# Two encoders of a recommendation tower: Strassen's seven products in two phases per layer, both batch halves in one weight pass

## The chip, the cores and the metric

The kernel runs on one core of one Trainium2 chip. The metric is the device time of one execution in microseconds; of several runs the median is given.

## What is computed

`r_x` is 1024 x 2048, weights are fp32. Only the parts that matter here:

```python
def enc(W1, b1, g, be, W2, b2):                      # W1, W2: 2048 x 2048
    h = gelu(layernorm(x @ W1.T + b1) * g + be)
    return (h @ W2.T + b2).reshape(B, 4, 512)
sr, si = enc(er...), enc(ei...)                      # real and imaginary part
... # complex attention over 4 positions, 8 heads, then a superposition
h = relu(concatenate([z, x]) @ W_top1 + b_top1)      # W_top1: 2560 x 512
... # two more layers
```

The product of `x` with the lower 2048 rows of `W_top1` is made together with the encoders ("top"). So the first stage, `encoders`, holds five products with the 1024 columns of `x` or `h`: four of 2048 x 2048, one of 2048 x 512.

## The kernel before

A matrix product in fp32 is made of three products: each operand is split into a high part (rounded to the PE's 32-bit format, fp32r) and a low part (the rest), and high x high, high x low and low x high are summed in PSUM.

The batch is cut in two halves of 512 columns; the program runs through all weights once per half. A half has 17 groups of 512 output rows: 4 for layer 1 of the real encoder (0 to 3), the top product (4), 4 for layer 1 of the imaginary one (5 to 8), and 4 each for the second layers (9 to 12, 13 to 16). A group has 8 slots. In a slot SP loads 512 KB of weights into one of two `w_raw` buffers (L177), ACT writes the high part (L246), DVE the low part (L311), and PE makes 4 row blocks x 2 depth blocks x 3 = 24 matmuls of 128x128 by 128x512 (L422). ACT's split waits until PE has left the buffer, PE waits for the low part.

The results stay on the chip. ACT drains layer 1 into `z` (L238). GpSimd adds the rows' sums into `colsum` (L369), PE averages them over partitions with one matmul (L400); DVE subtracts the mean (L323), ACT squares (L262), GpSimd sums the squares, DVE takes the reciprocal of the root (L327), GpSimd multiplies (L388), ACT applies gelu (L270) and makes `h_hi` (L274), DVE `h_lo` (L331). This work is spread by hand over the slots of later groups (`norm1`, `norm2`), so that PE has other products meanwhile. Layer 2's results are split by ACT (L230) and DVE (L342) and sent to memory by SP (L171), from where the next stage, `attention`, loads them as `s_in` (L544). `x` for a half is loaded into `z` and split (L206, L300). Consecutive groups of one kind are a loop on each engine, and so are the halves.

## Time and profile before

| | |
|---|---|
| median of 3 runs (lowest, highest) | 3098.91 us (3093.95, 3100.48) |
| the profiled execution | 3103.7 us, its span 3101.9 us |
| PE busy | 2831.6 us, 91% |
| DVE busy | 1640.2 us, 53% |
| ACT busy | 988.0 us, 32% |
| POOL (GpSimd) busy | 1176.5 us, 38% |
| granted PE clock, mean | 0.959 |
| moved by DMA | 357.19 MB, 115 GB/s |

Busy PE is not PE at its peak: matmuls overlap in the records (389 ns each, though they follow one another at a shorter distance). The distance between two matmuls, or between two slots, is the better reading. SP, PE, DVE, ACT and POOL each run their own instructions in order and wait on one another by semaphores; "idle before" in a row is the time that the engine stood, and the name behind the arrow is what ended it.

### The profile page before, as it was taken

Reading aid. Unit: us, or ns where it says so; the run is one execution under the profiler, and the core shown is the slowest. Engines: PE = TensorE matmul, PEld = TensorE weight load, DVE = VectorE, ACT = ScalarE, POOL = GpSimd, SP = SyncE. Lnnn points to the kernel's source line nnn. Section 1 sums busy time; section 2 is a strip of 40 time slices with the busy share of each in tenths; the row PEclk is TensorE's granted clock in tenths of the full one; section 3 lists DMA queues with packets and bytes.
Section 4 is the critical chain, followed back from the end, with each engine's and each line's share of the span. In section 5 each row is a group of like instructions: output and inputs, shape, how many; then the busy total and the mean of one; then the engine's idle time right before and its main releaser. Section 6 shows DMA issues by size and latency. Waiting matters only on the chain. (4 is left out here: it accounts for less than half of the span.)

```text
span 3101.9 us, 33751 instructions
## 1 busy us (share of the span) xinstructions
PE 2831.6 (91%) x12304; PEld 2306.1 (74%) x12304; DVE 1640.2 (53%) x1435; ACT 988.0 (32%) x1284; POOL 1176.5 (38%) x589
## 2 busy tenths in 40 slices
PE   7999999999899999999989999959999699995497
PEld 6877878778787787877868888748887487774374
DVE  3236233642223623354227999988557358888425
ACT  3235232532223523343222222313332233332324
POOL 0125120300002502130006777756666467787200
PEclk9999999999999999999989999969999899997698
DMA  3223224354322232435443333516664633331300
GB/s 143 95 88 102 95 88 156 136 177 152 114 95 88 97 100 88 153 117 199 152 134 89 89 89 89 166 48 184 179 178 129 200 97 95 99 99 51 129 27 1
DMA packets 359043, 357.19 MB, mean 115 GB/s; under 512 B 22243, under 2 KB 293491, under 8 KB 357237
## 3 DMA queue, kind: packets, MB, share of 16 engines
q1 hardware_dynamic: 280356, 314.34, 31.4%
q10 hardware_dynamic: 77488, 40.90, 4.9%
q8 instruction: 85, 1.39, 0.2%
q0 software_dynamic: 1056, 0.08, 0.1%
q14 instruction: 58, 0.47, 0.1%
HBM read 281.84 MB, written 73.40 MB: 115 GB/s over the span
## 5 line engine op out<-in xcount | busy, mean ns | idle before, releaser
L311 DVE TENSOR_TENSOR w_lo<-w_raw,w_hi 128x1024 fp32r<-128x1024 f32 x272 | 374.5, 1377 | 847.3 <-ACT w_hi L246 846.6
L246 ACT ACTIVATE w_hi<-w_raw 128x1024 fp32r<-128x1024 f32 x272 | 287.4, 1057 | 778.8 <-PE acc L422 778.7
L422 PE MATMUL acc<-moving_hi,w_hi 128*128 128x512 f32 x1152 | 455.4, 395 | 44.0 <-DVE w_lo L311 43.5
L422 PE MATMUL acc<-moving_hi,w_lo 128*128 128x512 f32 x1152 | 451.5, 392 | 0.0
L422 PE MATMUL acc<-moving_lo,w_hi 128*128 128x512 f32 x1152 | 451.4, 392 | 0.0
L927 POOL TENSOR_TENSOR qkv_prod<-q,k 128x2048 f32<-128x2048 f32 x64 | 295.9, 4626 | 338.6 <-ACT k L589 247.9
L422 PE MATMUL acc<-h_hi,w_hi 128*128 128x512 f32 x1024 | 403.4, 394 | 21.2 <-DVE w_lo L311 20.0
L682 PE MATMUL qkv_ps<-moving_hi,s_in 128*128 128x512 f32 x1280 | 400.7, 394 | 17.8 <-DMA s_in<-encoded 17.8
L422 PE MATMUL acc<-h_lo,w_hi 128*128 128x512 f32 x1024 | 400.1, 391 | 0.0
L422 PE MATMUL acc<-h_hi,w_lo 128*128 128x512 f32 x1024 | 399.7, 390 | 0.0
L369 POOL TENSOR_TENSOR colsum<-colsum,z 128x512 f32<-128x512 f32 x64 | 82.6, 1291 | 775.9 <-ACT z L238 767.4
L682 PEld LDWEIGHTS qkv_ps<-moving_hi,s_in 128*128 128x128 f32 x1280 | 242.1, 189 | 73.2 <-DMA s_in<-encoded 19.1
L422 PEld LDWEIGHTS acc<-moving_hi,w_hi 128*128 128x128 f32 x1152 | 218.5, 190 | 97.0 <-issue 29.2
L1165 PE MATMUL ri_ps<-int_w_hi,a_in 128*128 128x512 f32 x768 | 243.6, 399 | 26.4 <-DVE int_w_lo L1201 18.8
L422 PEld LDWEIGHTS acc<-moving_lo,w_hi 128*128 128x128 f32 x1152 | 218.6, 190 | 45.8 <-issue 0.7
L422 PEld LDWEIGHTS acc<-moving_hi,w_lo 128*128 128x128 f32 x1152 | 218.1, 189 | 45.8
L682 PE MATMUL qkv_ps<-moving_lo,s_in 128*128 128x512 f32 x640 | 251.6, 393 | 0.0
L422 PEld LDWEIGHTS acc<-h_hi,w_hi 128*128 128x128 f32 x1024 | 192.8, 188 | 69.2 <-DVE w_lo L311 22.2
L422 PEld LDWEIGHTS acc<-h_hi,w_lo 128*128 128x128 f32 x1024 | 193.1, 189 | 40.6
L422 PEld LDWEIGHTS acc<-h_lo,w_hi 128*128 128x128 f32 x1024 | 193.0, 189 | 40.4 <-issue 1.0
L388 POOL TENSOR_TENSOR z<-z,rstd 128x512 f32 x64 | 113.0, 1803 | 224.9 <-DVE rstd L327 224.9
L1165 PEld LDWEIGHTS ri_ps<-int_w_hi,a_in 128*128 128x128 f32 x768 | 146.9, 193 | 57.6 <-DVE int_w_lo L1201 19.2
(187 smaller groups left out, 4495.3 us busy)
## 6 DMA issues: line engine op xcount, KB each, us to landing
w_raw<-in_w_stream SPq DMA_DIRECT2D x274, 512.0 KB, 3.3
s_in<-encoded SPq DMA_DIRECT2D x512, 128.0 KB, 2.5
attended<-attn_staged ACTq DMA_DIRECT2D x128, 256.0 KB, 2.9
a_in<-attended SPq DMA_DIRECT2D x256, 128.0 KB, 2.2
encoded<-staged SPq DMA_DIRECT2D x48, 512.0 KB, 3.8
z<-in_x_stream SPq DMA_DIRECT2D x12, 1024.0 KB, 8.1
encoded<-squares SPq DMA_DIRECT2D x16, 512.0 KB, 3.8
ri<-in_w_int SPq DMA_DIRECT2D x6, 1024.0 KB, 7.4
```

Source lines behind the costliest of these rows:

```text
L246: nc.scalar.activation(w_hi[:, u, :, :], w_raw[:, u, :, :], ACT.Copy).then_inc(hi_ready, 1)
L311: nc.vector.tensor_tensor(w_lo[:, u, :, :], w_raw[:, u, :, :], w_hi[:, u, :, :].bitcast(F32), ALU.subtract).then_inc(lo_ready, 1)
L369: nc.gpsimd.tensor_tensor(colsum[:, :], colsum[:, :], src, ALU.add).then_inc(summed, 1)
L388: nc.gpsimd.tensor_tensor(z[:, bass.ds(i, 1), :], z[:, bass.ds(i, 1), :], rstd[:, :].unsqueeze(1), ALU.mult).then_inc(scaled, 1)
L422: last = nc.tensor.matmul(acc[:, c, :], a[:, s % 2, kk, c * P:(c + 1) * P], b[:, k, :], start=(k == 0 and n == 0), stop=(k == KT - 1 and n ...
L682: last = nc.tensor.matmul(ps[:, g % BANKS, :], s_in[:, x % RING, c, a, :], weights[w][:, c, :], start=start and i == 0, stop=stop and i == ...
L927: nc.gpsimd.tensor_tensor(prod[:, e, :, :], q_slot(t, n)[:, e:e + 1, :].broadcast_to([P, N, D]), k[:, t % 2, e, :, :], ALU.mult).then_inc( ...
L1165: last = nc.tensor.matmul(out, a[:, cc, x, :], w[:, m, 2 * cp + cc, :], start=first and k == 0, stop=final and k == 5)
```

## The change

`encoders` is written anew; `attention` and what follows stay as they are. Each product is cut into 2 x 2 blocks (two row blocks of 256 outputs per group, two depth halves, two batch halves) and made with Strassen's seven products. `W_OF` and `X_OF` say which weight blocks and which operand blocks a product needs: one block, or the sum or difference of two. A product has 1024 of depth, 256 rows and 512 columns; it is worked in two halves, called subs here (`q`), of 24 matmuls each.

A layer has two phases. In the first, every group makes products 5, 3 and 6; one result block of 256 rows x 512 columns is then complete, and two partial blocks go to memory (`part`). In the second, every group makes 1, 4, 7 and 2, with the partial blocks loaded again. The groups of the two first layers and the top share the first two phases (54 and 72 subs); the second layers have two phases each (24, 32, 24, 32): 238 subs in all. The program is written out, without loops. Both batch halves are in each product.

The operand blocks of a phase lie in four slots, each of two parts (`q`) of 1024 KB, as high and low part. A part is loaded (one or two blocks, into the room of its later high and low part), summed by GpSimd in two instructions (`sum_op`) if it has two blocks, split by ACT and DVE. When a phase ends, the slots are filled anew behind the last use of the old content (`formed_at`). Weights go through four buffers rather than two, with one or two loads per sub, GpSimd's sum (`sum_w`), ACT's and DVE's split. DVE adds the products into `enc_stage` (`drain`: 16 operations a group, 0 for product 5, 2 each for 3, 6, 4, 7, and 4 each for 1 and 2), and adds layer 1's blocks to the column sums. ACT sends the finished blocks to memory (`z`).

For the normalisation the rows of `z` come back from memory through a ring of 9 (`load_ln`): once to be centred (DVE), squared (ACT) and summed (GpSimd), and once more to be centred, scaled (DVE), put through gelu and sent to memory as `h` (ACT). `LN_BASE` and `ln_at` say at which sub: the first encoder has 2 rows per sub from sub 90, squares in the first 16 subs and gelu in the next 16; the second has 4 rows in 3 subs from sub 130. The semaphores are now the encoders' own, cleared at the end with a barrier of all engines.

```diff
-def encoders(nc, sem, dram, w_stream, x_stream, enc_cols, x_hi, x_lo):
+def encoders(nc, dram, w_stream, x_stream, enc_cols, moving_hi, moving_lo, base):
...
+    KT, BH, KS = IN // P, BATCH // 2, 4
+    ADD, SUB = ALU.add, ALU.subtract
+    W_OF = {1: ((0, 0), (1, 1), ADD), 2: ((1, 0), (1, 1), ADD), 3: ((0, 0),), 4: ((1, 1),),
+            5: ((0, 0), (0, 1), ADD), 6: ((1, 0), (0, 0), SUB), 7: ((0, 1), (1, 1), SUB)}
+    X_OF = {1: ((0, 0), (1, 1), ADD), 2: ((0, 0),), 3: ((0, 1), (1, 1), SUB), 4: ((1, 0), (0, 0), SUB),
+            5: ((1, 1),), 6: ((0, 0), (0, 1), ADD), 7: ((1, 0), (1, 1), ADD)}
+    FIRST, SECOND = (5, 3, 6), (1, 4, 7, 2)
+    TOP_GROUP, L1_GROUPS, GROUPS = 4, 9, 17
+    PHASES = ((0, 9, FIRST, None), (0, 9, SECOND, None), (9, 4, FIRST, 0), (9, 4, SECOND, 0), (13, 4, FIRST, 1), (13, 4, SECOND, 1))
...
+    def last_use(o, q):
+        f, i, p = OPS[o]
+        return T0[f + 1] - 2 * len(PHASES[f][2]) + 2 * i + q
+    def formed_at(o, q):
+        if o < 3:
+            return max(0, 2 * o + q - 1)
+        if o == 3:
+            return 36 + q
+        return last_use(o - 4, q) + (12 if o in (10, 17) else 6)
...
+    LN, LN_RING = 64, 9
+    LN_BASE = (90, 130)
+    def ln_at(x):
+        e, i = divmod(x, LN)
+        return LN_BASE[e] + (3 * i // 4 if e else i // 2)
...
+            def load_w(t):
+                if t >= KS:
+                    sp.wait_ge(w_used, t - KS + 1)
+                g = STEPS[t // 2][1]
+                for to, (r, k) in zip((w_a, w_b), w_parts(t)[:2]):
+                    sp.dma_start(to[:, t % KS, :, :], w_stream[((g * 2 + r) * 2 + k) * 2 + t % 2, :, :, :]
+                                 ).then_inc(w_landed[t % KS], 16)
...
+            def load_op(o, q):
+                if o >= 4:
+                    sp.wait_ge(w_used, last_use(o - 4, q) + 1)
...
+                    rows = x_stream if e is None else dram["h"][e]
+                    source = [rows[b * 4 + k * 2 + q, :, :, :] for k, b in x_parts(o)[:2]]
+                for hi, src in enumerate(source):
+                    sp.dma_start(op_slot(o, q, hi, raw=True), src).then_inc(op_landed[2 * (o % 4) + q], 16)
...
+            def load_ln(x):
+                e, rows, half, c = ln_of(x)
...
+                y = x - LN_RING
+                if y >= 0:
+                    if ln_of(y)[1]:
+                        sp.wait_ge(ln_moved[x % LN_RING], 16 * moves(x))
+                    else:
+                        sp.wait_ge(sq_added, squares_before(y + 1) + (y % 16 == 0))
+                sp.dma_start(ring[:, x % LN_RING, :], dram["z"][e, c, half, :, :]).then_inc(ln_moved[x % LN_RING], 16)
...
+            for t in range(SUBS + 2):
+                if t + 3 < SUBS:
+                    load_w(t + 3)
+                for o, q in loads(t):
+                    load_op(o, q)
+                if t + 2 < SUBS and (t + 2) % 2 == 0:
+                    f, g, p, o, n = STEPS[(t + 2) // 2]
+                    if p == 1:
+                        load_parts(n)
+                for x in ln_tasks(t + 1):
+                    load_ln(x)
...
+            def op_hi(o, q):
+                if len(x_parts(o)) == 3:
+                    act.wait_ge(op_summed, 2 * op_sums(o, q) + 2)
+                else:
+                    landed_op(act, o, q)
+                nc.scalar.activation(op_slot(o, q, 1), op_slot(o, q, 0, raw=True), ACT.Copy).then_inc(op_hi_made, 1)
...
+            def split_w(t):
+                if len(w_parts(t)) == 3:
+                    act.wait_ge(w_summed, w_sums(t) + 1)
+                else:
+                    act.wait_ge(w_landed[t % KS], 16 * w_loads(t))
+                    if t >= KS:
+                        act.wait_ge(w_used, t - KS + 1)
+                nc.scalar.activation(w_hi[:, t % KS, :, :], w_a[:, t % KS, :, :], ACT.Copy).then_inc(w_hi_made, 1)
...
+            def op_lo(o, q):
+                dve.wait_ge(op_hi_made, 2 * o + q + 1)
+                nc.vector.tensor_tensor(op_slot(o, q, 0), op_slot(o, q, 0, raw=True), op_slot(o, q, 1).bitcast(F32),
+                                        SUB).then_inc(op_lo_made, 1)
+            def split_w(t):
+                dve.wait_ge(w_hi_made, t + 1)
+                nc.vector.tensor_tensor(w_lo[:, t % KS, :, :], w_a[:, t % KS, :, :], w_hi[:, t % KS, :, :].bitcast(F32),
+                                        SUB).then_inc(w_lo_made, 1)
...
+            def drain(step):
+                f, g, p, o, n = STEPS[step]
+                I = [i for i, x in enumerate(STEPS) if x[4] == n]
+                for j in range(2):
+                    ps, e11, e22, third = bank(step, j), unit(n, 0, j), unit(n, 1, j), unit(n, 2, j)
+                    acc_made(step, j)
+                    if p == 3:
+                        wait_unit(dve, n, 2, j)
+                        dve.wait_ge(copied, COPIED[step] + j + 1)
+                        nc.vector.scalar_tensor_tensor(third, ps, bias(g, j, 0), e11, ADD, ADD).then_inc(drained, 1)
...
+                    elif p == 1:
+                        uses = sum(STEPS[last_step(m)][2] == 2 for m in range(n % 2, n + 1, 2))
+                        dve.wait_ge(part_landed[n % 2], 64 * uses)
+                        nc.vector.tensor_tensor(e11, ps, e11, SUB).then_inc(drained, 1)
+                        nc.vector.scalar_tensor_tensor(e22, ps, bias(g, j, 1), e22, ADD, ADD).then_inc(drained, 1)
...
+            def sum_w(t):
+                parts = w_parts(t)
+                if len(parts) < 3:
+                    return
+                pool.wait_ge(w_landed[t % KS], 16 * w_loads(t))
+                if t >= KS:
+                    pool.wait_ge(w_used, t - KS + 1)
+                into = w_a[:, t % KS, :, :]
+                nc.gpsimd.tensor_tensor(into, into, w_b[:, t % KS, :, :], parts[2]).then_inc(w_summed, 1)
...
+            def sum_op(o, q):
+                parts = x_parts(o)
+                if len(parts) < 3:
+                    return
+                landed_op(pool, o, q)
+                if o >= 4:
+                    pool.wait_ge(w_used, last_use(o - 4, q) + 1)
+                a, b = op_slot(o, q, 0, raw=True), op_slot(o, q, 1, raw=True)
+                for u in range(2):
+                    nc.gpsimd.tensor_tensor(a[:, 2 * u:2 * u + 2, :], a[:, 2 * u:2 * u + 2, :], b[:, 2 * u:2 * u + 2, :],
...
+            for t in range(SUBS):
+                sum_w(t)
+                for o, q in forms(t):
+                    sum_op(o, q)
+                for x in ln_tasks(t - 4):
+                    if not ln_of(x)[1]:
+                        add_square(x)
...
+            for t in range(SUBS):
+                step, q = t // 2, t % 2
+                f, g, p, o, n = STEPS[step]
+                if g == PHASES[f][0]:
+                    pe.wait_ge(op_lo_made, 2 * o + q + 1)
+                pe.wait_ge(w_lo_made, t + 1)
+                a_hi, a_lo = w_hi[:, t % KS, :, :], w_lo[:, t % KS, :, :]
+                b_hi, b_lo = op_slot(o, q, 1), op_slot(o, q, 0)
+                for j in range(2):
+                    if q == 0:
+                        free(step, j)
+                    for k in range(4):
+                        for i, (a, b) in enumerate(((a_hi, b_hi), (a_hi, b_lo), (a_lo, b_hi))):
+                            last = nc.tensor.matmul(bank(step, j), a[:, k, j * P:(j + 1) * P], b[:, k, :],
+                                                    start=q == 0 and k == 0 and i == 0, stop=q == 1 and k == 3 and i == 2)
+                    if q and j == 0:
+                        last.then_inc(made, 1)
+                last.then_inc(w_used, 1)
+                for e in range(2):
+                    if t == LN_BASE[e] - 1:
+                        pe.wait_ge(colsummed, COLSUMS[last_step(9 + (3, 8)[e]) + 1])
+                        if e:
+                            pe.wait_ge(centred, LN)
+                        statistic(mean_of(1), e, 1), statistic(mean_of(0), e, 0)
...
+    nc.clear_and_free_semaphores(owned)
+    nc.all_engine_barrier()
...
+    def quarters(w, rows):
+        groups = w.shape[1] // (rows * 256)
+        return w.reshape(2, 2, 4, P, rows, groups, 256).transpose(5, 4, 0, 1, 3, 2, 6).reshape(-1, P, 4, 256)
```

The order of GpSimd's work at the first phase change. Before, GpSimd only had column sums and the scaling of `z`, each in a loop (the rows around one scaling loop, some register rows left out; `rstd` is the reciprocal of the deviation):

```order
L388 ISA [waits rstd_made]
L388 TENSOR_TENSOR z<-z,rstd 128x512
L386 COMPARE_AND_BRANCH
L365 TENSOR_TENSOR colsum<-zeros 128x512 [waits stats_made]
L376 ISA
L368 ISA [waits drained]
L369 ISA [waits summed]
L369 TENSOR_TENSOR colsum<-colsum,z 128x512
```

Now, `enc_w_a` being a weight sum and `op_a` the sum of an operand part, GpSimd has, from sub 54's weights on (of the four operand parts the second instruction is shown once):

```order
L609 TENSOR_TENSOR enc_w_a<-enc_w_a,enc_w_b 128x1024 [waits w_used,w_landed2]
L620 TENSOR_TENSOR op_a_52<-op_a_52,op_b_50 128x1024 [waits w_used,op_landed0]
L620 TENSOR_TENSOR op_a_52<-op_a_52,op_b_50 128x1024
L609 TENSOR_TENSOR enc_w_a<-enc_w_a,enc_w_b 128x1024 [waits w_used,w_landed3]
L620 TENSOR_TENSOR op_a_52<-op_a_52,op_b_50 128x1024 [waits w_used,op_landed1]
L620 TENSOR_TENSOR op_a_51<-op_a_51,op_b_49 128x1024 [waits w_used,op_landed2]
L620 TENSOR_TENSOR op_a_51<-op_a_51,op_b_49 128x1024 [waits w_used,op_landed3]
L609 TENSOR_TENSOR enc_w_a<-enc_w_a,enc_w_b 128x1024 [waits w_used,w_landed2]
L609 TENSOR_TENSOR enc_w_a<-enc_w_a,enc_w_b 128x1024 [waits w_used,w_landed3]
```

The sums of sub 54 and 55 have operand sums between and behind them, and the sum for sub 58 stands behind all eight operand instructions.

DVE before, in a group with normalisation (`norm1`), where three centrings follow each weight split:

```order
L311 TENSOR_TENSOR w_lo<-w_raw,w_hi 128x1024 [waits w_hi_ready]
L321 ISA
L323 TENSOR_TENSOR z<-z,stat 128x512 [waits stats_made]
L323 TENSOR_TENSOR z<-z,stat 128x512 x2
L311 TENSOR_TENSOR w_lo<-w_raw,w_hi 128x1024 [waits w_hi_ready]
L323 TENSOR_TENSOR z<-z,stat 128x512 x3
```

Now at the same first phase change, `spare_lo` and `moving_lo` being low parts of operands, `enc_w_lo` of weights (L507 is the drain of product 6):

```order
L486 TENSOR_TENSOR enc_w_lo<-enc_w_a,enc_w_hi 128x1024 [waits w_hi_made]
L481 TENSOR_TENSOR spare_lo<-op_a_52,spare_hi 128x2048 [waits op_hi_made]
L507 TENSOR_TENSOR enc_stage<-enc_stage,acc 128x512 [waits acc_copied,acc_made]
L507 TENSOR_TENSOR enc_stage<-enc_stage,acc 128x512 [waits acc_copied,w_used]
L486 TENSOR_TENSOR enc_w_lo<-enc_w_a,enc_w_hi 128x1024 [waits w_hi_made]
L481 TENSOR_TENSOR moving_lo<-op_a_51,moving_hi 128x2048 [waits op_hi_made]
```

Low parts of operands now stand between the low parts of weights, and drains that wait for PE (`acc_made`, `w_used`) between them.

## Rows read from the trace of the kernel before

**Rows 1.** Stages: window; us, then each engine's busy us (count), granted clock, DMA share, GB/s.

```profile
20.00:230.00 210.00, 206.55 (x899) 169.62 (x900) 58.43 (x50) 55.28 (x63) 33.88 (x27) 1.00 0.29 94
...
20.00:1574.00 1554.00, 1508.56 (x6544) 1233.92 (x6544) 569.62 (x475) 518.65 (x618) 295.28 (x199) 0.99 0.35 120
1587.00:2435.00 848.00, 790.93 (x3520) 646.70 (x3520) 637.36 (x545) 226.82 (x366) 530.88 (x128) 0.96 0.44 123
2435.00:3102.00 667.00, 531.90 (x2240) 425.31 (x2240) 421.17 (x405) 227.74 (x291) 349.14 (x257) 0.89 0.28 87
```

**Rows 2.** Timeline of ACT in group 10: start, us, engine, line, operation, idle before.

```profile
488.49 1.06 ACT L246 ACTIVATE w_hi<-w_raw 128x1024 fp32r<-128x1024 f32 x1 [4.38 <-PE acc L422]
...
510.25 1.06 ACT L246 ACTIVATE w_hi<-w_raw 128x1024 fp32r<-128x1024 f32 x1 [4.38 <-PE acc L422]
```

**Rows 3.** Timeline of ACT and PE at the start.

```profile
5.98 1.91 ACT L206 ACTIVATE moving_hi<-z 128x2048 fp32r<-128x2048 f32 x1 [3.94 <-DMA z<-in_x_stream]
...
13.43 1.91 ACT L206 ACTIVATE moving_hi<-z 128x2048 fp32r<-128x2048 f32 x1 [0.58 <-DMA z<-in_x_stream]
...
27.42 1.06 ACT L246 ACTIVATE w_hi<-w_raw 128x1024 fp32r<-128x1024 f32 x1 [7.69 <-PE acc L422]
...
20.27 0.79 PE L422 MATMUL acc<-moving_hi,w_hi 128*128 128x512 f32 x1 [20.27 <-DVE w_lo L311]
```

**Rows 4.** Timeline of PE and SP from the encoders to attention.

```profile
1573.38 0.39 PE L422 MATMUL acc<-h_hi,w_lo 128*128 128x512 f32 x1
...
1579.10 0.36 SPq L538 DMA_DIRECT2D qkv_prod<-in_bias_rows  x1
...
1586.83 1.22 PE L682 MATMUL qkv_ps<-moving_hi,s_in 128*128 128x512 f32 x2 [13.05 <-DMA s_in<-encoded]
```

**Rows 5.** Waits of the encoders' matmuls and weight loads: us, times, longest.

```profile
PE acc L422 <- DVE w_lo L311: 63.6, 26, 20.3
...
PEld acc L422 <- issue: 36.2, 18, 20.3
```

**Rows 6.** Lines one by one: count, ns of one (min/median/max), first and last start, form.

```profile
L400 PE MATMUL stat<-colsum,mean_w x16: 590/590/591, 206.7 to 1352.1; 128*128 128x512 f32 x16
...
L1330 POOL TENSOR_TENSOR ri<-ri x16: 2332/2366/2405, 2550.4 to 2889.1; 128x1024 f32<-128x1024 f32 x16
...
L311 DVE TENSOR_TENSOR w_lo<-w_raw,w_hi x272: 1160/1226/2323, 18.8 to 1564.0; 128x1024 fp32r<-128x1024 f32 x136
...
L342 DVE SCALAR_TENSOR_TENSOR staged<-acc,enc_columns,staged x48: 743/751/753, 474.7 to 1575.0; 128x512 fp32r<-128x512 f32 x48
...
L300 DVE TENSOR_TENSOR moving_lo<-z,moving_hi x12: 2291/2292/2293, 7.9 to 1467.9; 128x2048 fp32r<-128x2048 f32 x12
...
L369 POOL TENSOR_TENSOR colsum<-colsum,z x64: 1285/1292/1305, 62.5 to 1210.8; 128x512 f32<-128x512 f32 x64
...
L327 DVE RECIPROCAL rstd<-rstd x4: 3353/3353/3354, 253.0 to 1353.4; 128x512 f32<-128x512 f32 x4
```

**Rows 7.** DMA of the first 60 us in 40 slices, and issues: count, size, us to landing.

```profile
GB/s 0 93 410 431 426 426 410 437 407 415 85 0 0 0 292 243 164 0 0 0 115 235 0 0 229 131 0 35 314 0 0 169 180 0 3 314 33 0 60 289
...
w_raw<-in_w_stream SPq DMA_DIRECT2D x274, 512.0 KB, 3.3
...
pair_dots<-in_w_int SPq DMA_DIRECT2D x1, 1024.0 KB, 13.9
```

**Rows 8.** Lines one by one, as in 6; then VectorE and GpSimd in attention (timeline).

```profile
L331 DVE TENSOR_TENSOR h_lo<-z,h_hi x64: 680/1651/1783, 261.3 to 1404.9; 128x512 fp32r<-128x512 f32 x64
...
L388 POOL TENSOR_TENSOR z<-z,rstd x64: 1292/1740/2277, 256.6 to 1383.0; 128x512 f32 x64
...
L323 DVE TENSOR_TENSOR z<-z,stat x64: 671/676/689, 207.8 to 1252.6; 128x512 f32<-128x512 f32 x64
...
2404.43 3.63 POOL L940 TENSOR_TENSOR qkv_prod<-v_odd,w_soft 128x2048 f32<-128x2048 f32 x1 [1.96 <-DVE v_mixed L892]
...
2405.53 3.61 DVE L885 TENSOR_TENSOR qkv_prod<-qkv_prod 128x1024 f32<-128x1024 f32 x1
```

More of the change, by code:

```diff
@@ new lines, in bank, with unit, colsum, mean_of @@
+        def bank(step, j):
+            return acc[:, step % 2 * 2 + j, :]
+        def unit(n, kind, j):
+            return stage[:, buffer(n, kind, j), :]
+        def colsum(e, half):
+            return (sum_r, sum_i)[e][:, half, :]
+        def mean_of(half):
+            return stat[:, 1 - half, :]
+        def var_of(half):
+            return stat[:, 3 - half, :]
+        def bias(g, j, r):
+            if layer(g) == "top":
+                return zero[:, :]
+            c = chunk(g, j, r)
+            return cols[:, encoder(g), 0 if layer(g) == "l1" else 3, c:c + 1]
@@ L173, in group @@
-            def group(half, g, before):
-                for s in range(SLOTS):
-                    sp.wait_ge(lo_ready, pair(half, g, s) + 3)
-                    sp.dma_start(w_raw[:, s % 2, :, :], w_stream[g * SLOTS + s + 2, :, :, :]).then_inc(raw_landed[s % 2], 16)
-                    if s == 0 and before in ("top", "s2"):
-                        out(half, g - 1)
-                    if isinstance(g, int) and g == G_X and s < X_PARTS:
-                        sp.wait_ge(hlo_ready, half * 32 + 32)
-                        load_x((half + 1) * X_PARTS + s, s)
@@ L185, in _ @@
-            with nc.sync.Fori(0, HALVES) as half:
-                def run(first, last):
-                    before = kind(first - 1) if first else None
-                    if first == last:
-                        group(half, first, before)
-                    else:
-                        with nc.sync.Fori(first, last + 1) as g:
-                            group(half, g, before)
-                schedule(run)
-                out(half, GROUPS - 1)
-            for b in range(3):
-                sp.wait_ge(sent[b], 16 * (HALF_SENDS[b] * HALVES + 1))
@@ L346, in what @@
-            def what(g):
-                return {0: "s1", 9: "s2r", 13: "s2i"}[max(b for b in (0, 9, 13) if b <= g)]
-            with nc.vector.Fori(0, HALVES) as half:
-                def run(first, last):
-                    before = what(first - 1) if first else None
-                    if first == last:
-                        group(half, first, before)
-                    else:
-                        with nc.vector.Fori(first, last + 1) as g:
-                            group(half, g, before)
-                schedule(run)
-                drain(half, GROUPS - 1, "s2i")
+            nc.vector.memset(zero[:, :], 0.0).then_inc(consts, 1)
@@ L430, in _, with statistic @@
-            with nc.tensor.Fori(0, HALVES) as half:
-                def run(first, last):
-                    moving = (x_hi, x_lo) if first < G_S2R else (h_hi, h_lo)
-                    if first == last:
-                        group(half, first, moving)
-                    else:
-                        with nc.tensor.Fori(first, last + 1) as g:
-                            group(half, g, moving)
-                schedule(run)
+            def statistic(into, e, half):
+                nc.tensor.matmul(into, mean_w[:, :], colsum(e, half), start=True, stop=True).then_inc(stats_made, 1)
@@ L1702, in lay_out @@
     out = {
[L1703 removed]
+        "w_stream": w_stream,
         "x_stream": np.concatenate([x_parts.transpose(3, 0, 2, 1, 4).reshape(-1, P, 4, 512),
```

650 lines of the change are left out of this document (387 added, 263 removed).

## Prediction

> **What bounds the kernel now.** I read the stages first [rows 1]. From 20 to 1574 us the encoders run: TensorE is busy 1508.56 of 1554 us at a granted clock of 0.99, VectorE 570, ScalarE 519, GpSimd 295. The two later stages (848 and 667 us) run code that the change leaves alone. So only the first stage counts, and there TensorE is the bound. Next the pitch [rows 2]: ScalarE splits a weight pair as soon as TensorE has left one, and these splits stand (510.25 - 488.49)/4 = 5.44 us apart. One slot is 24 matmuls, so 227 ns each, and 2 halves x 17 groups x 8 slots = 272 slots make 1479.7 us. TensorE starts at 20.27 [rows 3] and ends at about 1573.8 [rows 4]: 1553.5 us, 73.8 above that. The waits [rows 5] name most of it: 63.6 us for split weights, of which 20.3 are the start, so 43.3; and 36.2 us of "issue" with the same 20.3 in it, so 15.9 us at loop jumps. The rest is 16 statistics matmuls (9.4 us) and a slow first slot (27.42 - 20.27 = 7.15 us).
>
> **The multiply.** Seven products of half the rows, columns and depth replace eight. I call half a product a sub: 24 matmuls of the same shape, so 5.44 us. 17 groups x 7 x 2 = 238 subs make 1294.7 us, 185.0 less. The program is written out, so the 15.9 us of jumps go. Eight statistics stay: 8 x 0.59 = 4.7 us [rows 6].
>
> **What must keep up.** Each sub needs 1 or 2 weight loads, in 5 of 7 products a GpSimd sum of 128x1024, ScalarE's high part (1.06), VectorE's low part (1.23). The nearest row for the sum is a 128x1024 addition on GpSimd, 2.37 us in the median, 2.33 at least; I take 2.33 [rows 6]. Four weight buffers stand where two stood, so in a quiet stretch a sub's weights are asked for 16.3 us ahead and are ready 3.3 + 2.33 + 1.06 + 1.23 = 7.9 us later [rows 2, 6, 7]. I cost this at nothing; what hides it is that lead of 8.4 us. The drains are 16 VectorE operations of 0.68 to 0.75 us per group, 0.8 us a sub, also hidden, and so are the sends.
>
> **GpSimd and VectorE take turns.** The low part of h, with both inputs in SBUF, takes 0.68 us alone and 1.65 in the median, when GpSimd scales z beside it; that scaling goes from 1.29 to 1.74. In attention a VectorE operation starts at 2405.53 while GpSimd's runs until 2408.06 and ends at 2409.14, 1.08 later: it stood still meanwhile. Centring, with one input in PSUM, stays within 0.671 and 0.689 [rows 8]. So I add GpSimd's sums, VectorE's splits, additions to the column sums and low parts up as if on one door, and leave the drains out.
>
> **Five phase changes.** At each, new operand parts must be loaded, summed, split. Take the first; zero is the end of sub 50. In front of sub 54's weights, since the end of sub 48 (-10.9), 7 units of 1024 KB are asked for; the four x loads landed 2.48 us apart [rows 3], so they need 17.4, land at 6.5, and with some 1.5 us of latency at 8.0. From there the door is never free: 12 sums x 2.33 (sub 54, 55, 58, 59; four operand parts of two sums each) + 5 weight splits x 1.23 + 4 operand splits x 2.29 = 43.4 us, so sub 58's weights are ready at 51.4. Without a wait it would start at 16.3 + 4 x 5.44 = 38.1. Loss 13.3 us; five times, 66.5. The lower bound is zero: GpSimd's sums alone, 11 x 2.33, end at 33.6, and 2.3 us of splits still meet 38.1. I take the upper end, since each splitter stands behind the sum that it waits for, in order. At the third change five subs carry squares too, 1.33 x 1.29 each: 8.6 us.
>
> **Normalisation of the first encoder.** It runs over 32 subs at two rows each. While squares are summed, eight subs need the door for 8 x 1.23 + 6 x 0.68 + 6 x 2.33 + 16 x 1.29 = 48.5 us against 43.5: 10 us over 16 subs, of which the lead hides some. In the next 16, VectorE has 9.8 (splits) + 8.6 (drains) + 4.1 (column sums) + 32 x 0.68 = 44.3 us per 43.5, some 5 us of turns, and two reciprocals of 3.35 [rows 6]. I take 8 us for each half, 16; bounds 0 and 35. SP loads rows behind the rows' sends and the weights stand behind those loads in its queue, so lateness reaches TensorE. The second encoder has 1.33 rows a sub and no column sums (28 of 32.6 us at the door): nothing.
>
> **Start.** Before sub 5 can run, 15 units must land, at 2.48 each after 3.5: 40.7 us. Then come two operand sums, one weight sum, their splits and the turns, 14.4 us: sub 5 starts at 55.1 and ends at 60.6, 28.0 more than six subs. Without turns it is 23.9.
>
> **End.** Now 5.3 us pass from TensorE's last matmul to the first load of attention, and 7.7 more to its first matmul [rows 4]. Afterwards four drains, two pairs of high parts through a ring of two and the sends come first, about 10 us, and a clearing of semaphores with a barrier: +6 us (bounds 0 and 12).
>
> **Sum.** 28.0 + 1294.7 + 4.7 + 66.5 + 8.6 + 16, and 5 for a lower clock behind these stalls (attention, with its short stalls, has 0.96 [rows 1]): TensorE leaves the encoders at 1423.5 rather than 1573.8. 150.3 less 6 is 144 us. Against the profiled execution (3103.7: 3101.9 of span, 1.8 around it) that is 2960; it lies 4.8 above the median of the three runs, so **2955**.
>
> **DMA.** The tightest stretch is the second half of the first normalisation: per eight subs 14 weight loads of 0.524 MB, 4 partial results and 6 results of 0.262, 16 rows in and 16 out: 18.3 MB in 43.5 us, 421 GB/s. The start showed 410 to 437 [rows 7], which just carries it. The page "DMA: Bandwidth & Descriptors" of the Trainium skill (Specifications) gives about 358 GB/s as the limit for HBM per core. The trace's start runs above it for over 10 us, so I keep the row. By the page, the sum below for a slow DMA would be 3006 us, as an estimate.
>
> **Rivals.**
> - Turns cost nothing, as when each side finds the door free: phase changes and normalisation hidden, start 23.9. TensorE ends at 1323, the gain is 244, the time **2855**. For it: VectorE and GpSimd each stand idle for more than half of the stage [rows 1]. Against it: the medians in [rows 8]. 15%.
> - DMA is the bound in the dense stretches. Quiet weight loads move 94 GB/s at a share of 0.29 [rows 1], 324 at full share. At 324 the first normalisation's second half takes 421/324 of 87 us (+26), the second encoder's, 394 GB/s over 131 us, +28, each phase change 7 units x 0.76 (+27 for five), the start +11: 92 us more, **3047**. Part of it is likelier than all. Against it: the start's 410 to 437. 20%.
> - Slower than before: the four weight buffers turn too slowly. Before is matched if a sub takes (1567.8 - 32.7)/238 = 6.45 us, four of them 25.8, less 5.44 of use: 20.4 us to refill a buffer. Sum, both splits and a turn on each side are 2.33 + 1.06 + 1.23 + 2.33 + 1.23 = 8.2, so it decides at a landing time of 12.2 us. Weights land in 3.3 now, but the slowest of the queued 1024 KB loads took 13.9 [rows 7]; with that a sub takes 6.88 and the time is **3202**. For it: phase changes and row loads share the queues. Against it: outside them weights and results need 230 GB/s, half of what the start moved. 5%.
>
> **How the numbers follow.** The forecast has 60% (2900 to 3000), the rivals 15, 20 and 5. The range leaves out the slower case, the far half of the second rival and much of the first: 2870 to 3035. Faster by over 0.2% (6 us, about what a measurement of this kernel can tell) are the first three cases, 95%; within it 1%; slower 4%.
>
> **What would show it.** Right: 5712 matmuls 227 ns apart in long runs without gaps; TensorE waiting for low parts in five clusters of 10 to 20 us at the phase changes, ending with a weight split behind a GpSimd sum; low parts above 1.23 us; encoders over at about 1424. Wrong: gaps that end in a landing weight or row (the DMA rival), gaps all through the phases (the slower one), or no clusters (the first). A pitch other than 227 ns would undo the first term.

## The result and the profile after

The changed kernel takes **3065.7 us** (median of 4 runs, 3061.1 to 3075.3) against 3098.9 (4 runs, 3094.0 to 3100.5): ratio 0.990, 95% interval 0.9872 to 0.9927. The forecast of 2955 had the sign right and a gain of 144 us where 33 came, so that over three quarters of it are missing; the range ended at 3035. The execution profiled took 3075.3 (span 3073.2), the longest of the four; the forecast for it was 2960.

The stages of the kernel after, in the form of [rows 1] (window; us, then the busy us of PE, PEld, DVE, ACT and POOL with counts, granted clock, DMA share, GB/s):

```profile
20.00:1537.00 1517.00, 1366.39 (x5712) 1107.63 (x5711) 933.85 (x864) 517.75 (x582) 736.31 (x288) 0.95 0.77 279
50.00:312.00 262.00, 249.80 (x1077) 205.36 (x1076) 107.45 (x93) 70.84 (x79) 93.47 (x36) 0.97 0.61 211
312.00:337.00 25.00, 25.00 (x112) 20.71 (x111) 5.00 (x5) 5.35 (x7) 5.11 (x3) 1.00 0.94 366
337.00:385.00 48.00, 32.57 (x121) 25.18 (x120) 40.58 (x20) 19.68 (x15) 43.31 (x14) 0.84 0.72 280
385.00:545.00 160.00, 160.00 (x704) 132.41 (x704) 89.55 (x100) 34.06 (x35) 50.54 (x21) 1.00 0.67 229
...
1561.00:2410.00 849.00, 788.96 (x3520) 645.14 (x3519) 636.63 (x545) 226.58 (x364) 531.75 (x129) 0.96 0.44 123
2410.00:3073.00 663.00, 530.77 (x2240) 424.71 (x2240) 421.23 (x405) 227.88 (x291) 346.06 (x256) 0.89 0.28 86
```

The two later stages are as before. In a quiet stretch (385 to 545) TensorE has no gap: 704 matmuls in 160 us, 227 ns each. The line of the first phase change (337 to 385) shows the trouble: TensorE busy 32.57 of 48 us at a clock of 0.84, GpSimd busy nearly all of it. The waits of the encoders, where [rows 5] had 63.6 and 36.2 us:

```profile
POOL enc_w_a L609 <- DMA enc_w_b<-in_w_stream: 750.5, 132, 19.9
ACT enc_w_hi L341 <- POOL enc_w_a L609: 481.2, 138, 10.2
DVE enc_w_lo L486 <- ACT enc_w_hi L341: 376.1, 121, 10.0
PE acc L673 <- DVE enc_w_lo L486: 144.5, 39, 14.6
PEld acc L673 <- issue: 121.0, 38, 14.5
...
DVE ln_ring L559 <- DMA ln_ring<-enc_z: 80.2, 29, 7.6
```

TensorE waits for low parts, VectorE for high parts, ScalarE for sums, GpSimd for loads. To place it, I took the start of all 5712 matmuls and summed what lies beyond 227 ns from one to the next: **225.4 us**, of it 160.1 in 47 stretches of over 0.7 us, nearly all of them waits, and 65.3 in shorter ones, most of it matmuls at half clock behind the waits. (7.1 us of the whole are the statistics' own matmuls.) By place (a slot is a sub, counted from 0): start 20.2 (beside the first matmul at 14.6); the five phase changes 21.4, 29.8, 32.8, 31.0 and 19.9; the three early operands (slots 35, 134 and 192) 10.8, 17.4 and 10.7; the first normalisation 25.3, the second 6.0.

The first phase change on GpSimd and VectorE (start, us, engine, line, operation, count). Zero, where slot 50 ends and slot 51 starts, is at 323.5:

```profile
336.67 2.39 POOL L609 TENSOR_TENSOR enc_w_a<-enc_w_a,enc_w_b 128x1024 f32<-128x1024 f32 x1 [5.08 <-DMA enc_w_b<-in_w_stream]
339.01 5.67 POOL L620 TENSOR_TENSOR op_a<-op_a,op_b 128x1024 f32<-128x1024 f32 x2
344.64 2.40 POOL L609 TENSOR_TENSOR enc_w_a<-enc_w_a,enc_w_b 128x1024 f32<-128x1024 f32 x1
346.99 20.98 POOL L620 TENSOR_TENSOR op_a<-op_a,op_b 128x1024 f32<-128x1024 f32 x6
367.93 7.76 POOL L609 TENSOR_TENSOR enc_w_a<-enc_w_a,enc_w_b 128x1024 f32<-128x1024 f32 x2
376.32 3.78 POOL L609 TENSOR_TENSOR enc_w_a<-enc_w_a,enc_w_b 128x1024 f32<-128x1024 f32 x1 [0.63 <-DMA enc_w_b<-in_w_stream]
```

```profile
349.11 5.58 DVE L552 TENSOR_TENSOR colsum_i<-colsum_i,enc_stage 128x512 f32<-128x512 f32 x2
354.62 3.38 DVE L486 TENSOR_TENSOR enc_w_lo<-enc_w_a,enc_w_hi 128x1024 fp32r<-128x1024 f32 x1
357.92 4.45 DVE L481 TENSOR_TENSOR spare_lo<-op_a,spare_hi 128x2048 fp32r<-128x2048 f32 x1
...
373.35 4.49 DVE L481 TENSOR_TENSOR moving_lo<-op_a,moving_hi 128x2048 fp32r<-128x2048 f32 x1
377.76 0.68 DVE L511 TENSOR_TENSOR enc_stage<-acc,enc_stage 128x512 f32<-128x512 f32 x1
...
379.62 0.74 DVE L512 SCALAR_TENSOR_TENSOR enc_stage<-acc,enc_columns,enc_stage 128x512 f32<-128x512 f32 x1
380.28 1.21 DVE L486 TENSOR_TENSOR enc_w_lo<-enc_w_a,enc_w_hi 128x1024 fp32r<-128x1024 f32 x1
```

Slot 54's weights land at 336.6, 13.1 after zero. From there until its sum for slot 60 ends at 380.1 GpSimd has only one gap (0.63 us), and slot 58's low part is ready at 381.5: **44.8 us**, where the forecast's sum of turns was 43.4. A sum takes 2.39 us with VectorE quiet and 3.5 beside it; two column sums, of 0.69 each in the median, take 5.58. TensorE in the same stretch (idle before in brackets):

```profile
342.56 0.77 PE L673 MATMUL acc<-spare_hi,enc_w_hi 128*128 128x512 f32 x1 [2.57 <-issue]
343.12 0.63 PE L673 MATMUL acc<-spare_lo,enc_w_hi 128*128 128x512 f32 x1
343.55 0.63 PE L673 MATMUL acc<-spare_hi,enc_w_lo 128*128 128x512 f32 x1
...
345.84 0.39 PE L673 MATMUL acc<-spare_hi,enc_w_lo 128*128 128x512 f32 x1
346.07 0.40 PE L673 MATMUL acc<-spare_hi,enc_w_hi 128*128 128x512 f32 x1
...
358.14 0.77 PE L673 MATMUL acc<-spare_hi,enc_w_hi 128*128 128x512 f32 x1 [8.50 <-DVE enc_w_lo L486]
381.59 0.47 PE L673 MATMUL acc<-moving_hi,enc_w_hi 128*128 128x512 f32 x1 [2.31 <-DVE enc_w_lo L486]
```

Slot 58 starts 58.1 after zero instead of 38.1. Behind the wait of 2.57 us matmuls start 0.43 apart for 3 us, then 0.23; the granted clock is 0.51 from 342 to 345 and 1.00 from 385 on. The loads between 318 and 345 (size, median us to landing; in that time 410 GB/s):

```profile
op_a<-in_x_stream SPq DMA_DIRECT2D x5, 1024.0 KB, 16.6
op_b<-in_x_stream SPq DMA_DIRECT2D x3, 1024.0 KB, 16.2
enc_w_a<-in_w_stream SPq DMA_DIRECT2D x5, 512.0 KB, 12.5
```

### The profile page after: what moved, and what is told of

Read it like the earlier page. It is cut to its first block and busy times, and to the rows that moved or that the text cites. A ratio compares the mean times of both kernels' runs of the same rounds, so it can differ in the third digit from the quotient of the medians.

```text
span 3073.2 us, 31279 instructions
## 1 busy us (share of the span) xinstructions
PE 2692.1 (88%) x11488; PEld 2182.3 (71%) x11488; DVE 2009.7 (65%) x1831; ACT 985.3 (32%) x1248; POOL 1623.2 (53%) x679
## 3 DMA queue, kind: packets, MB, share of 16 engines
q10 hardware_dynamic: 125296, 127.96, 12.6%
## 5 line engine op out<-in xcount | busy, mean ns | idle before, releaser
L609 POOL TENSOR_TENSOR enc_w_a<-enc_w_a,enc_w_b 128x1024 f32<-128x1024 f32 x170 | 450.0, 2648 | 773.6 <-DMA enc_w_b<-in_w_stream 750.5
L486 DVE TENSOR_TENSOR enc_w_lo<-enc_w_a,enc_w_hi 128x1024 fp32r<-128x1024 f32 x238 | 359.1, 1510 | 386.5 <-ACT enc_w_hi L341 376.1
L673 PE MATMUL acc<-spare_hi,enc_w_hi 128*128 128x512 f32 x944 | 386.1, 409 | 97.7 <-DVE enc_w_lo L486 86.4
L673 PE MATMUL acc<-moving_hi,enc_w_hi 128*128 128x512 f32 x960 | 387.5, 404 | 67.5 <-DVE enc_w_lo L486 58.1
L341 ACT ACTIVATE enc_w_hi<-enc_w_a 128x1024 fp32r<-128x1024 f32 x238 | 252.1, 1060 | 598.5 <-POOL enc_w_a L609 481.2
L673 PE MATMUL acc<-moving_lo,enc_w_hi 128*128 128x512 f32 x960 | 382.5, 398 | 0.0
L673 PE MATMUL acc<-moving_hi,enc_w_lo 128*128 128x512 f32 x960 | 381.1, 397 | 0.0
L673 PE MATMUL acc<-spare_lo,enc_w_hi 128*128 128x512 f32 x944 | 380.6, 403 | 0.0
L673 PE MATMUL acc<-spare_hi,enc_w_lo 128*128 128x512 f32 x944 | 379.0, 401 | 0.0
L936 PEld LDWEIGHTS qkv_ps<-moving_hi,s_in 128*128 128x128 f32 x1280 | 241.4, 189 | 83.2 <-DMA s_in<-encoded 29.2
L673 PEld LDWEIGHTS acc<-spare_lo,enc_w_hi 128*128 128x128 f32 x944 | 186.2, 197 | 38.9 <-issue 0.2
L620 POOL TENSOR_TENSOR op_a<-op_a,op_b 128x1024 f32<-128x1024 f32 x60 | 197.7, 3319 | 4.1 <-DMA op_b<-in_x_stream 4.1
```

Of the source, the lines that this page charges most:

```text
L341: nc.scalar.activation(w_hi[:, t % KS, :, :], w_a[:, t % KS, :, :], ACT.Copy).then_inc(w_hi_made, 1)
L486: nc.vector.tensor_tensor(w_lo[:, t % KS, :, :], w_a[:, t % KS, :, :], w_hi[:, t % KS, :, :].bitcast(F32), SUB).then_inc(w_lo_made, 1)
L609: nc.gpsimd.tensor_tensor(into, into, w_b[:, t % KS, :, :], parts[2]).then_inc(w_summed, 1)
L620: nc.gpsimd.tensor_tensor(a[:, 2 * u:2 * u + 2, :], a[:, 2 * u:2 * u + 2, :], b[:, 2 * u:2 * u + 2, :], parts[2]).then_inc(op_summed, 1)
L673: last = nc.tensor.matmul(bank(step, j), a[:, k, j * P:(j + 1) * P], b[:, k, :], start=q == 0 and k == 0 and i == 0, stop=q == 1 and k == ...
L936: last = nc.tensor.matmul(ps[:, g % BANKS, :], s_in[:, x % RING, c, a, :], weights[w][:, c, :], start=start and i == 0, stop=stop and i == ...
```

## The experiments

Theories: **turns** (GpSimd's sums and VectorE's splits pass one at a time, as through one door, and what stands at it is more than I counted) and **memory** (loads land late). The table gives the time of each kernel (e11: median of five runs, the others one run; the changed kernel's own runs differ by 14 us), and the us that its slots lose, worked out from matmul starts as above. The losses of the changed kernel are those of its profiled execution, 3075.3, so they are some 10 us too many beside its 3065.7. Changes 2 and 3 stand for slots 123 to 130 and 145 to 159, which in the changed kernel hold 1.8 us each of the statistics' matmuls.

| Kernel | time | start | early operands | changes 1 to 5 | both normalisations | all |
|---|---|---|---|---|---|---|
| changed | 3065.7 | 20.2 | 38.9 | 21.4, 29.8, 32.8, 31.0, 19.9 | 31.3 | 225.4 |
| e1 tiny sums | 2934.0 | 7.4 | 0 | 7.2, 10.3, 22.0, 12.6, 8.7 | 18.6 | 87.6 |
| e2 no second loads | 2937.2 | 9.7 | 6.7 | 6.2, 13.0, 18.7, 15.7, 6.4 | 14.5 | 90.9 |
| e4 neither | 2867.3 | 1.8 | 0 | 0, 1.7, 4.5, 7.3, 0 | 10.6 | 25.9 |
| e8 second loads once | 3006.7 | 20.2 | 23.9 | 13.2, 22.1, 24.8, 21.2, 12.0 | 21.7 | 160.1 |
| e9 tiny splits | 2959.8 | 11.5 | 16.4 | 8.1, 19.9, 17.5, 15.6, 8.6 | 13.2 | 112.1 |
| e7 tiny operand sums | 2981.6 | 10.4 | 11.1 | 9.9, 16.9, 25.2, 17.8, 13.4 | 25.2 | 130.2 |
| e5 spread | 3030.7 | 19.2 | 4.7 | 19.0, 32.7, 32.4, 29.8, 19.2 | 19.6 | 177.4 |
| e12 rows apart | 3052.9 | 19.8 | 38.9 | 20.5, 28.7, 20.2, 21.7, 19.3 | 33.6 | 203.2 |
| e3 sums on VectorE | 2985.9 | 11.2 | 19.0 | 9.3, 18.1, 29.2, 19.1, 10.9 | 21.1 | 139.3 |
| e6 e3 and e5 | 2964.2 | 11.2 | 0.3 | 9.0, 15.6, 30.9, 18.7, 10.3 | 19.6 | 116.7 |
| e11 e3, e5, e12 | 2957.9 | 11.2 | 4.3 | 10.1, 18.0, 15.4, 9.9, 10.5 | 31.0 | 112.2 |

**Sums or loads (e1, e2, e4).** e1 cuts both sums to 128x8 (the weights' is shown first); e2 (shown second, for the weights) drops the second loads and adds a tile to itself; e4 does both.

```diff
-                nc.gpsimd.tensor_tensor(into, into, w_b[:, t % KS, :, :], parts[2]).then_inc(w_summed, 1)
+                nc.gpsimd.tensor_tensor(into[:, 0, 0:8], into[:, 0, 0:8], w_b[:, t % KS, 0, 0:8], parts[2]).then_inc(w_summed, 1)
```

```diff
-                nc.gpsimd.tensor_tensor(into, into, w_b[:, t % KS, :, :], parts[2]).then_inc(w_summed, 1)
+                nc.gpsimd.tensor_tensor(into, into, into, parts[2]).then_inc(w_summed, 1)
...
-                for to, (r, k) in zip((w_a, w_b), w_parts(t)[:2]):
+                for to, (r, k) in zip((w_a, w_b), w_parts(t)[:1]):
```

> Leaves out all but 128x8 elements of each of GpSimd's sums of weights and of operands (every load and every wait stays). Two theories for why TensorE leaves the encoders at 1536.8 us rather than at the predicted 1423.5. Turns (GpSimd's sums and VectorE's splits share one door, and the sums hold it longer than I costed): most of the 243 us beyond 238 slots goes, TensorE leaves at 1360 to 1400, time 2890 to 2930 us. Memory (the loads of both parts land late because the DMA queues are full): nothing of that changes, TensorE leaves at 1510 to 1537, time 3040 to 3066.

> Leaves out the load of the second part of each summed weight and operand; GpSimd adds (or subtracts) the first part and itself, so as many sums of the same size. Turns: only the late landing at the five phase changes and at the start goes (about 5 us each, 10 at the start): TensorE leaves at about 1500, time about 3030 us. Memory: it leaves at 1400 to 1430, time 2930 to 2960.

> Both together: no second loads and sums of 128x8 elements. By either theory what is left is the start (about 20 us), the statistics and little else: TensorE leaves at 1330 to 1350, time 2860 to 2880 us. If it leaves after 1370, a third cause (normalisation rows, the clock) holds over 20 us of the excess.

Each alone gives some 130 us (3065.7 to 2934.0 and 2937.2), both together 198, not 260. Landing and sums are one chain against one budget: what either saves beyond the loss is worth nothing. So e1 and e2 refute neither theory, though e1 lies 4 above the span of turns and e2 within that of memory. e4 leaves the encoders at 1332.6, within its 1330 to 1350: no third cause of 20 us is left. e2 also mixes two effects: a sum of a tile with itself took 1.89 us where VectorE was quiet.

**Loads alone (e8).** The second part is loaded for the first buffers only; later sums read the stale buffer, so they still read two tiles (shown for the weights' count and sum).

```diff
-        return sum(len(w_parts(x)[:2]) for x in range(t % KS, t + 1, KS))
+        return sum(len(w_parts(x)[:2 if x < KS else 1]) for x in range(t % KS, t + 1, KS))
...
+                other = w_b[:, t % KS, :, :] if t < KS else w_hi[:, t % KS, :, :].bitcast(F32)
+                nc.gpsimd.tensor_tensor(into, into, other, parts[2]).then_inc(w_summed, 1)
```

> As in the run without second loads, but the first four operands and weight buffers are loaded in both parts, and later sums read the first part and what the buffer of the second still holds (stale, wrong values), so that each sum still reads two tiles; a sum of a tile with itself took 1.89 us rather than 2.40 where VectorE was idle, which had mixed two effects in that run (129 us gained). Turns: the door stays as long as in the changed kernel; with half as much to land, the landing after the phase change moves from 13 to 6 or 7 us, so 6 us go at each of five phase changes, the early operands stay, some 5 to 10 go in the first normalisation: 3015 to 3035 us. Memory: most of the 129 us comes again: 2940 to 2970. The start keeps its loads in both.

3006.7: 59 us, more than the turns theory allowed, less than the 96 that memory asked for at least. Slot 54's sum on GpSimd and slot 58's start in e8's timeline (zero is at 319.8):

```profile
326.06 2.38 POOL L610 TENSOR_TENSOR enc_w_a<-enc_w_a,enc_w_hi 128x1024 f32<-128x1024 f32 x1 [5.31 <-DMA enc_w_a<-in_w_stream]
```

```profile
371.10 0.47 PE L674 MATMUL acc<-moving_hi,enc_w_hi 128*128 128x512 f32 x1 [2.31 <-DVE enc_w_lo L486]
```

The weights land 6.3 after zero instead of 13.1, and slot 58 starts at 51.3 instead of 58.1. The door stays at 45 us; what lands 6.8 earlier ends 6.8 earlier.

**The door (e9, e7).** In e9 VectorE splits 128x8 (shown for the weights, the operands' alike) and TensorE multiplies the high parts three times; in e7 the operand sums alone are 128x8.

```diff
-                nc.vector.tensor_tensor(w_lo[:, t % KS, :, :], w_a[:, t % KS, :, :], w_hi[:, t % KS, :, :].bitcast(F32),
+                nc.vector.tensor_tensor(w_lo[:, t % KS, 0, 0:8], w_a[:, t % KS, 0, 0:8], w_hi[:, t % KS, 0, 0:8].bitcast(F32),
...
-                    for i, (a, b) in enumerate(((a_hi, b_hi), (a_hi, b_lo), (a_lo, b_hi))):
+                    for i, (a, b) in enumerate(((a_hi, b_hi), (a_hi, b_hi), (a_hi, b_hi))):
```

> VectorE forms only 128x8 elements of each low part in the encoders, and TensorE multiplies the high parts three times instead (as many matmuls and weight loads of the same shape); GpSimd's sums and all loads stay. Turns: the door loses 5 x 1.23 + 4 x 2.29 us per phase change and GpSimd's sums fall to 2.40 us: landing 13.1 + 12 x 2.40 + 2 = 44 us against 38, 6 us lost per change rather than 20 to 33, the early operands lose 0 to 3: TensorE leaves at 1420 to 1450, time 2950 to 2980 us. Rival (GpSimd is slow by itself or by the DMA beside it, VectorE's splits cost it nothing): sums stay at 2.65 and 3.3, time 3040 to 3066.

> Leaves out all but 128x8 elements of the operand sums alone (60 of the 230 sums); weight sums, loads and waits stay. Turns as queued at the phase changes: 8 x 3.5 = 28 of the 44.8 us between the landing and slot 58's weights go, so the phase changes lose 0 to 5 us each and the early operands nothing: most of the 132 us that the tiny sums gave comes back, time 2940 to 2965. Rival (the 170 weight sums, 450 us on GpSimd, slow everything a little): 3000 to 3040 us.

e9, whose edit touches neither GpSimd nor a load, gives 106 us. The costliest groups of the changed kernel, then of e9 (us, mean ns of one, idle before):

```profile
L609 POOL TENSOR_TENSOR enc_w_a<-enc_w_a,enc_w_b 128x1024 f32<-128x1024 f32 x170 | 450.0, 2648 | 773.6 <-DMA enc_w_b<-in_w_stream 750.5 <-PE acc L673 23.1
L620 POOL TENSOR_TENSOR op_a<-op_a,op_b 128x1024 f32<-128x1024 f32 x60 | 197.7, 3319 | 4.1 <-DMA op_b<-in_x_stream 4.1
```

```profile
L610 POOL TENSOR_TENSOR enc_w_a<-enc_w_a,enc_w_b 128x1024 f32<-128x1024 f32 x170 | 410.2, 2414 | 765.8 <-DMA enc_w_b<-in_w_stream 724.4 <-PE acc L674 41.3
L621 POOL TENSOR_TENSOR op_a<-op_a,op_b 128x1024 f32<-128x1024 f32 x60 | 146.0, 2458 | 8.9 <-DMA op_b<-in_x_stream 8.9
```

With the same loads beside them, the same sums fall from 3319 to 2458 ns and from 2648 to 2414: that VectorE's splits hold GpSimd's sums up is shown. The 106 us hold the time of the splits themselves too. e7 gives 84 us where I expected 100 to 125: the early operands keep 11.1 us where I had nothing, the changes 10 to 25 where I had 0 to 5. Change 3 keeps most, 25 us, so something else stands there.

**Early operands (e5).** In the changed kernel the first of them stands at the door so (GpSimd, then TensorE's slot 37):

```profile
226.19 2.40 POOL L609 TENSOR_TENSOR enc_w_a<-enc_w_a,enc_w_b 128x1024 f32<-128x1024 f32 x1 [6.35 <-DMA enc_w_b<-in_w_stream]
228.54 5.73 POOL L620 TENSOR_TENSOR op_a<-op_a,op_b 128x1024 f32<-128x1024 f32 x2
234.24 2.41 POOL L609 TENSOR_TENSOR enc_w_a<-enc_w_a,enc_w_b 128x1024 f32<-128x1024 f32 x1
236.61 7.13 POOL L620 TENSOR_TENSOR op_a<-op_a,op_b 128x1024 f32<-128x1024 f32 x2
```

```profile
244.88 0.79 PE L673 MATMUL acc<-spare_hi,enc_w_hi 128*128 128x512 f32 x1 [7.02 <-DVE enc_w_lo L486]
```

In e5 the second half is formed four slots after the first.

```diff
-            return 36 + q
-        return last_use(o - 4, q) + (12 if o in (10, 17) else 6)
+            return 36 + 4 * q
+        return last_use(o - 4, q) + (12 + 4 * q if o in (10, 17) else 6)
```

> Changes only where the early operand (the first of phases 2, 4 and 6) is formed: its second half comes 4 slots after its first instead of 1. Turns, with a queue of refills that I costed at nothing: slots 35 to 37, 134 to 138 and 192 to 194 lost 10.8, 17.6 and 10.8 us because two halves (four sums of 3.3 to 3.5 us, two splits) met the weight sums of two neighbouring slots; spread, each half has four slots, so these losses fall to 0 to 3 each: TensorE leaves at 1500 to 1510, time 3030 to 3040 us. Rival (those slots lose to the clock or to the results' sends, not to the sums): 3060 to 3075.

As the turns theory said: 38.9 falls to 4.7, and the time by 35 us with no work removed.

**Rows and phase changes (e12).** One line moves the second normalisation's rows out of changes 3 and 4.

```diff
-        return LN_BASE[e] + (3 * i // 4 if e else i // 2)
+        return LN_BASE[e] + i // 2 + (10 if e and i >= 32 else 0)
```

> The changed kernel with one edit: the second encoder's normalisation at 2 rows a slot in slots 130 to 145 and 156 to 171, so that no row falls in the phase change at 148 to 156 nor in the one at 177 to 185 (sums stay on GpSimd, early operands stay). In the changed kernel these two lost 33 and 31 us where the first and the last phase change lost 21 and 20. If a phase change by itself costs some 20 us and the rest is the rows that meet it, each falls to 18 to 23, about 23 us less in the two, while the denser rows give back some 10 where they meet the early operand (slots 134 to 145) and later: 3045 to 3060 us. If those changes are dearer for another reason, they stay at 30 to 33, and the time is 3065 to 3080.

Changes 3 and 4 fall from 32.8 and 31.0 to 20.2 and 21.7, beside 20.5 and 19.3 for the first and last (in slots 148 to 156 alone, change 3 falls from 30.1 to 20.9). So a phase change by itself costs 20.4 (mean of the four).

**The clock (e10).** Small matmuls fill TensorE's waits in change 1.

```diff
+            FILL = {54: 14, 55: 42, 57: 10, 58: 12}
...
+                for _ in range(FILL.get(t, 0)):
+                    nc.tensor.matmul(stat[:, 0, 0:P], mean_w[:, :], mean_w[:, :], start=True, stop=True)
```

> In the first phase change alone TensorE fills its waits with small matmuls (128x128, into a bank that nothing reads then): 14, 42, 10 and 12 ahead of slots 54, 55, 57 and 58. In the changed kernel 5.3 us of this change are matmuls at half clock after waits. If the clock is a cost of its own, slot 59 starts some 5 us earlier (at 384 rather than 389 us) and the time is 3060. If the chain of sums and splits sets the pace, TensorE waits for what the clock gives back: slot 59 starts within 2 us of 389, and the time is 3063 to 3075.

Between the two: 3063.0, which the 14 us of spread don't tell from no change. In change 1 what half clock costs falls from 5.3 to 0.4 us, while the time that no slot's matmul fills grows from 16.1 to 18.6; slot 59 starts 62.7 after zero instead of 65.2. But e5, whose edit doesn't touch these slots, starts it at 62.7 too, without any filling (slots 58 and 59 of e5, zero at 312.2; then of e10, zero at 322.5):

```profile
369.34 0.47 PE L673 MATMUL acc<-moving_hi,enc_w_hi 128*128 128x512 f32 x1 [2.29 <-DVE enc_w_lo L486]
...
374.86 0.39 PE L673 MATMUL acc<-moving_hi,enc_w_hi 128*128 128x512 f32 x1
```

```profile
379.59 0.48 PE L676 MATMUL acc<-moving_hi,enc_w_hi 128*128 128x512 f32 x1
...
385.13 0.39 PE L676 MATMUL acc<-moving_hi,enc_w_hi 128*128 128x512 f32 x1
```

Slot 58 starts 57.1 after zero with the filling, and 58.1, 57.2 and 57.2 without it (changed, e5, e12). So filling the earlier waits gains nothing that the spread doesn't hold: TensorE waits for the door. What is a cost is half clock behind the last wait: slot 58 then takes 7.2 us (changed, e12) rather than 5.5 (e5, e10), 1.6 more. The other changes were not filled, so this is shown for the first alone.

**A faster version (e3, e6, e11).** e3 moves both sums to VectorE, one slot ahead of the split; e6 adds e5's edit; e11 adds e12's, with the early operand of the fourth phase four slots later.

```diff
                 for o, q in forms(t):
                     op_lo(o, q)
+                if t + 1 < SUBS:
+                    sum_w(t + 1)
+                    for o, q in forms(t + 1):
+                        sum_op(o, q)
```

> The whole computation, with all sums of weights and operands issued by VectorE one slot ahead of the split, GpSimd left with the squares alone. Turns: a sum costs about 1.25 us (as VectorE's split of the same size where GpSimd is idle) where GpSimd's takes 2.65 to 3.32, and no turn is taken; the chain at a phase change is 12 x 1.25 + 5 x 1.25 + 4 x 2.3 = 30 us from a landing at 13, so ready at 43 against 38: about 5 us lost per phase change rather than 20 to 33, close to the kernel with tiny sums (2934). TensorE leaves at 1405 to 1445, time 2935 to 2975 us. Memory: late loads are what counts, no change, 3050 to 3075. A third way: VectorE's queue, in order and now with some 300 us more in it, becomes the bound: above 3075.

> The two edits before this together, the whole computation. Turns: with VectorE's sums the early operand costs little already, so the spread gives 0 to 10 us more than the sums alone: 2930 to 2970 us. If the two gains simply add (about 100 and 30), it is 2935; if VectorE is the bound, the spread gives its 30 us again.

> The whole computation: sums on VectorE and the early operands spread (2964 us in one run), and the second encoder's normalisation at 2 rows a slot in slots 130 to 145 and 156 to 171, none between (1.33 a slot in 130 to 177 before), with the early operand of phase 4 four slots later. With the two edits, slots 148 to 156 lost 31 us and 178 to 185 19, where rows, squares and the row reads that SP waits behind meet a phase change. If that meeting is the cause, 148 to 156 lose about 12 and 178 to 185 about 10, and the denser rows cost some 5: 2935 to 2950 us. If it is not (loads and sums of the phase change alone), 2955 to 2975 us.

VectorE's sum in e3:

```profile
L575 DVE TENSOR_TENSOR enc_w_a<-enc_w_a,enc_w_b 128x1024 f32<-128x1024 f32 x170 | 221.6, 1303 | 216.3 <-DMA enc_w_b<-in_w_stream 214.5 <-PE acc L675 1.7
```

1303 ns instead of 2648, and the sums take no turns: e3 takes 2985.9, 11 above its expectation; change 1 still loses 9.3 rather than 5, change 3 still has its rows, and the early operands still lose 19.0. e6 takes 2964.2: the spread gives 18.7 us at the early operands, where I had expected 0 to 10 in all. e11 takes **2957.9** (2956.7 to 2961.9): **0.954** of the kernel before, 95% interval 0.9529 to 0.9555. Its slots 148 to 156 lose 11.1 and 178 to 185 9.9, as the first theory had it (the 15.4 of the table holds 4.5 at slot 145), but the denser rows take 11.4 more than in e6 in the normalisations and 4.0 at the early operand, not 5 in all, so that e11 lies in the rival's span. The gain of 6 us on e6, seen once, is within what single runs differ by.

## Why the prediction was right and wrong

**Right.** The pitch (227 ns) and with it the multiply's 185 us; the turns as a sum on one door (43.4 forecast, 44.8 measured for the first phase change); clusters that end with a weight split; quiet stretches without gaps. That the sum fits so closely is in part luck: two column sums (1.4 us alone) and the four drains from 377.76 on (2.6), which weren't in it, stand in the measured stretch too, so that some 3 us of the rest must have overlapped. Slot 58's split stood behind those drains in VectorE's order, not behind a GpSimd sum. The four-buffer rival fell: between the clusters, weights arrive in time.

**Wrong.** TensorE leaves the encoders at 1537.2 rather than 1423.5. Of these 113.7 us:

- **"Land at 6.5 and with some 1.5 us of latency at 8.0"** is the step that failed in every phase change. The weights landed at 13.1. I had 7 units of 1024 KB to land until then; from 312 to 337 the queues moved 366 GB/s x 25 us = 9.2 MB, 8.7 such units. ScalarE's queue moved 0.5 of these MB, two partial results; the other 1.2 MB beyond the 7 units must belong to loads asked for behind the weights and moved beside them: the operand part asked for 0.8 us behind landed 2.5 behind. At 2.48 us a unit this is some 4 of the 5.1 us; in the first 3 us the queues moved only 111 GB/s. With the landing at 6.3 (e8), slot 58 starts at 51.3, where I had 51.4 for its weights, and all five changes lose 7.7 to 9.8 less. Late landing and 1.4 us more at the door turn 13.3 into 20; five times 20.4 against 66.5: **+35.5**.
- **"Five times"** took the first change for all. The third and fourth meet rows, squares and scaling of the second normalisation, the second, by its place, the end of the first: 134.9 - 102.0 = 32.9 against the 8.6 that I had for squares: **+24.3**. e12 shows it for two of the three; for the second it was not tested, and 3.6 us of this are statistics.
- **Early operands** stood in no term. Two halves, with four sums, two splits and two slots' weights, wait at the door within 11 us: **+38.9**, and e5 shows it. "Of a step that is moved, all it issues counts" was done for the phase changes and not for these.
- Normalisations and statistics 31.3 against 20.7, **+10.6** (the second, costed at nothing, has 6.0, and the statistics are 16 matmuls, not 8: 7.1 us in all, with the 3.6 above, against 4.7); start 34.8 against 28.0, **+6.8**, which was not taken apart; the 5 for the clock is contained in the measured losses, **-5**; the rest, 2.6, is mostly the pitch (227 ns by 5712 is 1.9 above 238 x 5.44). The slow first slot of the kernel before was misread: 5.44 of its 7.15 us are the slot itself, but no later term uses it.
- The way to attention took 23.4 us instead of 13.05 [rows 4], +10.4 where I had 6:

```profile
1560.57 1.22 PE L936 MATMUL qkv_ps<-moving_hi,s_in 128*128 128x512 f32 x2 [23.41 <-DMA s_in<-encoded]
```

**The rivals.** 3047 for a slow DMA came nearest, for another reason. Its rate of 324 GB/s is not what happened: the queues moved 410 GB/s while the weights were late. The page "DMA: Bandwidth & Descriptors" of the Trainium skill (Specifications) puts HBM at about 358 GB/s per core; this stretch ran above it for 27 us, so that limit didn't set the time here. What counted was how much the queues had to move. From 735 to 770, at the end of the first normalisation, the queues were full as well (share 1.03, 409 GB/s), so that part of its loss may be of this kind; no run sets it apart. And memory and turns, which I had as rivals, act one behind the other: e1, e2 and e4 show that either is hidden once the other is short.
